# Four attention layers on one core: loads, projections and normalisation steps placed elsewhere within a unit, with other buffer counts

## The diff under test

- `moving` has five slots (four before) and `probs` a ring of two tiles (three before); two constants that lay in the third tile lie in `full`.
- The loads of the second third of the next unit are issued at tile 10 (15 before), and the row of maxima of its first third at tile 14 (15 before).
- The Q and K projections of heads 4 to 6 come at tiles 1, 3, 5, 7, 9 and 11, in the middle of a tile's pieces (at tiles 12 to 17, at their start, before). Their split into two parts on GpSimd and their stores follow them.
- In head 3 the statistics are taken at tiles 0 to 5, two a tile (one a tile at 0 to 11 before); the two small matmuls come at tiles 7 and 9 (12 and 15 before); the 18 dependent steps after them are laid one by one between the pieces of tiles 9 to 12; the two passes that write the normalised `xb` come at tiles 14 and 15 of head 3 (tiles 1 and 2 of head 4 before).
- The loads and stores of `xb` are cut in halves, which are issued after the row loads of tiles 9 and 10 of the same heads (before: one transfer ahead of tile 0's row load); the weights come at tile 11.

```diff
-RING = 3
+RING = 2
-SLOTS = 4
+QK_AT = 1
+SLOTS = 5
...
         elif s + 1 < STAGES and j == 3:
-            late = [("gn", s + 1, 0), None, None, ("gn", s + 1, 1)]
+            plan[u][7][4].append(("gn", s + 1, 0))
+            plan[u][9][2].append(("gn", s + 1, 1))
         elif s + 1 < STAGES and 4 <= j < 7:
-            late = [("qk", s + 1, j - 4, g) for g in range(NB)]
+            for g in range(NB):
+                plan[u][QK_AT + 2 * g][3].append(("qk", s + 1, j - 4, g))
...
-                if j == 0:
-                    sp.wait_ge(for_dve, place["v", s, QT // 2 - 1] + 1)
-                    x_load(s - 1 if s else 1)
-                    if s % 2 and s + 1 < STAGES:
-                        sp.wait_ge(dve_read, place["v", s, QT // 2 - 1] + 1)
-                        weights((s + 1) // 2)
...
-                if j == 3 and s:
-                    x_store(s - 1)
-                if u == UNITS - 4:
-                    sp.wait_ge(x_stored, 16 * (STAGES - 1))
-                    x_load(STAGES - 1)
...
+                    if j == 0 and t in (9, 10):
+                        sp.wait_ge(for_dve, place["v", s, QT // 2 - 1] + 1)
+                        x_load(s - 1 if s else 1, t - 9)
+                    if j == 0 and t == 11 and s % 2 and s + 1 < STAGES:
+                        sp.wait_ge(dve_read, place["v", s, QT // 2 - 1] + 1)
+                        weights((s + 1) // 2)
+                    if j == 3 and t in (9, 10) and s:
+                        x_store(s - 1, t - 9)
+                    if u == UNITS - 4 and t in (9, 10):
+                        sp.wait_ge(x_stored, 32 * (STAGES - 1))
+                        x_load(STAGES - 1, t - 9)
...
+                    if t == 14 and 0 <= u + 1 < UNITS:
+                        top_load(u + 1, 0)
...
+                    if t == 10 and 0 <= u + 1 < UNITS:
+                        slot_load(u + 1, 1)
                     if t == 15 and 0 <= u + 1 < UNITS:
-                        slot_load(u + 1, 1)
-                        top_load(u + 1, 0)
                         top_load(u + 1, 1)
                     if t == 16 and 0 <= u + 1 < UNITS:
                         slot_load(u + 1, 2)
                         top_load(u + 1, 2)
-                    if s + 1 < STAGES and 4 <= j < 7 and t >= 14:
-                        qk_store(s + 1, j - 4, t - 14)
-                    if s + 1 < STAGES and 5 <= j < 8 and t < 2:
-                        qk_store(s + 1, j - 5, t + 4)
+                    if s + 1 < STAGES and 4 <= j < 7 and t > QK_AT and (t - QK_AT) % 2 and t - QK_AT < 2 * NB:
+                        qk_store(s + 1, j - 4, (t - QK_AT) // 2)
...
             for u in range(-2, UNITS):
                 s, j = divmod(u, HEADS) if u >= 0 else (-1, -1)
+                projecting = s + 1 < STAGES and 4 <= j < 7
+                if projecting:
+                    for g in range(3):
+                        split(s + 1, j - 4, g)
                 if u >= 1:
                     normalise(u - 1)
+                if projecting:
+                    split(s + 1, j - 4, 3)
                 if u + 2 < UNITS:
                     for r in range(NB):
+                        if projecting and r in (1, 3):
+                            split(s + 1, j - 4, 4 + r // 2)
                         low(u + 2, r)
-                if s + 1 < STAGES and 4 <= j < 7:
-                    for g in range(NB):
-                        split(s + 1, j - 4, g)
+                elif projecting:
+                    split(s + 1, j - 4, 4)
+                    split(s + 1, j - 4, 5)
...
                         if s + 1 < STAGES and j == 3:
-                            if i == 1 and t < 12:
-                                last = stat(s + 1, t)
-                            if i == 0 and t == 12:
+                            if i in (1, 3) and t < NB:
+                                last = stat(s + 1, 2 * t + i // 2)
+                            if i == 0 and t == NB:
                                 aggregate(s + 1, last)
...
-                        if s + 1 < STAGES and j == 4 and i == 3 and t in (1, 2):
-                            normalise(s + 1, t - 1)
+                        if s + 1 < STAGES and j == 3:
+                            k = 6 * (t - 9) + i - 3
+                            if 0 <= k < 18:
+                                linked()
+                                group_scale(k)
+                            if i == 3 and t in (14, 15):
+                                linked()
+                                normalise(s + 1, t - 14)
```

More of the change, by code:

```diff
@@ L171, in build @@
         c_keys, c_max = probs[:, 0, :], probs[:, 1, :]
-        c_tab = probs[:, 2, 0:LAYERS * 2 * TBW].rearrange("p (l d k) -> p l d k", l=LAYERS, d=2)
-        c_tabl = probs[:, 2, 1024:1024 + LAYERS * 2 * TBW].rearrange("p (l d k) -> p l d k", l=LAYERS, d=2)
+        c_tab = full[:, 0:LAYERS * 2 * TBW].rearrange("p (l d k) -> p l d k", l=LAYERS, d=2)
+        c_tabl = full[:, 1024:1024 + LAYERS * 2 * TBW].rearrange("p (l d k) -> p l d k", l=LAYERS, d=2)
         work = ctx.enter_context(nc.psum_tensor("work", [P, 8, 512], F32))
@@ L239, in _, with x_load, x_store @@
         def _(sp):
-            def x_of(s):
+            def x_load(s, m):
                 l, b = divmod(s, IMAGES)
                 src = a["x"] if l == 0 else x_dram
[L243 to L252, removed]
+                sp.dma_start(xb[:, m, :], src[m * HALF:(m + 1) * HALF, b * N:(b + 1) * N]).then_inc(x_in, 16)
+            def x_store(s, m):
+                sp.wait_ge(dve_read, place["fin", s, NB - 1, m] + 1)
+                dst = (x_dram if s + IMAGES < STAGES else a["out"])[m * HALF:(m + 1) * HALF]
+                sp.dma_start(dst[:, (s % IMAGES) * N:(s % IMAGES + 1) * N], xb[:, m, :]).then_inc(x_stored, 16)
             def weights(l):
@@ L376, in _ @@
                 sp.dma_start(dst, a[name]).then_inc(const_in, 16)
-            x_load(0)
+            x_load(0, 0)
+            x_load(0, 1)
             weights(0)
@@ L460, in _ @@
                 ao_load(STAGES - 1, g)
-            x_store(STAGES - 1)
-            sp.wait_ge(x_stored, 16 * STAGES)
+            x_store(STAGES - 1, 0)
+            x_store(STAGES - 1, 1)
+            sp.wait_ge(x_stored, 32 * STAGES)
         @block.gpsimd
@@ L596, in stat @@
                 else:
-                    dve.wait_ge(x_in, 16 * (s + 1))
+                    dve.wait_ge(x_in, 32 * (s + 1))
                 return dve.bn_stats(stats[:, m, g, :], xb[:, m, g * BLK:(g + 1) * BLK])
@@ L613, in group_mean, with group_scale, linked @@
                 dve.tensor_tensor(gv[:, :], gt[:, :], mv[:, :, 1], ALU.add).then_inc(gn_ready, 1)
[L615 to L625, removed]
+            def group_scale(k):
+                if k == 0:
+                    step = dve.tensor_scalar(gr[:, :].bitcast(I32), gv[:, :].bitcast(I32), -0.5, SEED, ALU.mult, ALU.add)
+                elif k == 17:
+                    step = dve.scalar_tensor_tensor(out=gn[:, :], in0=gm[:, :], scalar=-1.0, in1=gr[:, :],
+                                                    op0=ALU.mult, op1=ALU.mult)
+                elif k % 4 == 1:
+                    step = dve.tensor_tensor(gt[:, :], gr[:, :], gr[:, :], ALU.mult)
+                elif k % 4 == 2:
+                    step = dve.tensor_tensor(gt[:, :], gt[:, :], gv[:, :], ALU.mult)
+                elif k % 4 == 3:
+                    step = dve.tensor_scalar(gt[:, :], gt[:, :], -0.5, 1.5, ALU.mult, ALU.add)
+                else:
+                    step = dve.tensor_tensor(gr[:, :], gr[:, :], gt[:, :], ALU.mult)
+                links[0] += 1
+                step.then_inc(gn_link, 1)
+            def linked():
+                dve.wait_ge(gn_link, links[0])
             def normalise(s, m):
                 if s >= 2:
-                    dve.wait_ge(x_stored, 16 * (s - 1))
+                    dve.wait_ge(x_stored, 32 * (s - 1))
                 dve.tensor_scalar(xb[:, m, :], xb[:, m, :], gr[:, m:m + 1], gn[:, m:m + 1], ALU.mult, ALU.add)\
@@ L643, in consume @@
                     if g == 0 and m == 0:
-                        dve.wait_ge(x_in, 16 * (s + 3 if s + 1 < STAGES else STAGES + 2))
+                        dve.wait_ge(x_in, 32 * (s + 3 if s + 1 < STAGES else STAGES + 2))
                     xs = xb[:, m, g * BLK:(g + 1) * BLK]
@@ L652, in consume @@
                     else:
-                        group_scale(bank)
+                        links[0] += 1
+                        dve.tensor_scalar(gv[:, :], bank[0:HALF, 0:2], EPS, None, ALU.add).then_inc(gn_link, 1)
+                        linked()
                         dve.sem_inc(dve_read, 1)
@@ L704, in _ @@
                             if item == ("gn", 0, 1):
+                                for k in range(18):
+                                    group_scale(k)
+                                    linked()
                                 normalise(0, 0)
```

## What the kernel has to compute

```python
def attention_layer(x, qkv_w, qkv_b, proj_w, proj_b, rel_pos_h, rel_pos_w):   # per image
    q, k, v = split(x @ qkv_w + qkv_b)                 # 12 heads, 16 channels, S = 2304
    attn = (q * 16 ** -0.5) @ k.T
    rel_h = einsum('bhwc,hkc->bhwk', r_q, Rh)
    rel_w = einsum('bhwc,wkc->bhwk', r_q, Rw)
    attn = softmax(attn + rel_h[:, :, :, :, None] + rel_w[:, :, :, None, :])
    return (attn @ v) @ proj_w + proj_b

x = x + L0(_gn(x));  x = x + L1(_gn(x));  x = x + L2(_gn(x));  x = x + L3(_gn(x))
```

## Baseline

| | |
|---|---|
| median of 3 runs | 7275.24 us (7269.46 to 7281.24) |
| the profiled execution's own time | 7286.74 us |
| its span | 7285.0 us |
| PE busy | 6943.9 us, 95% |
| DVE busy | 5490.2 us, 75% |
| ACT busy | 4652.3 us, 64% |
| POOL busy | 931.5 us, 13% |
| mean granted clock of TensorE | 0.978 of full speed |
| DMA | 1013.72 MB, mean 139 GB/s |

### Profiler output for the unedited kernel

The page is one execution under the profiler, slowest core; times in us unless marked ns, Lnnn a source line. Parts: engine busy times, 40 slices in busy tenths (PEclk is TensorE's granted clock), DMA queues, the critical chain, the costliest instruction groups (busy, mean ns, idle before and its releaser), DMA issues.

```text
span 7285.0 us, 139171 instructions
## 1 busy us (share of the span) xinstructions
PE 6943.9 (95%) x53600; PEld 4318.7 (59%) x53600; DVE 5490.2 (75%) x10165; ACT 4652.3 (64%) x10033; POOL 931.5 (13%) x967
## 2 busy tenths in 40 slices
PE   6999999999999999999999999999999999999998
PEld 4655656556565565656656566565665656656654
DVE  5776777767777677877878778787777877777773
ACT  2666666666666666666666666666666666666665
POOL 2111111120101101011101111111101021111110
PEclk8999999999999999999999999999999999999999
DMA  5566566556665666656666656666566665566664
GB/s 142 128 138 146 134 139 145 140 141 139 137 152 131 151 130 146 144 133 145 131 147 143 147 137 140 139 152 142 130 141 137 149 145 138 132 146 143 137 135 95
DMA packets 306018, 1013.72 MB, mean 139 GB/s; under 512 B 107152, under 2 KB 196688, under 8 KB 215632
## 3 DMA queue, kind: packets, MB, share of 16 engines
q1 hardware_dynamic: 305360, 1004.81, 60.8%
HBM read 745.26 MB, written 255.69 MB: 137 GB/s over the span
## 4 chain that ended last, share of the span: by engine, by line
PE 88%; DMA 4%; DVE 3%; issue 2%; SPq 2%; POOL 1%; ACT 1%; POOLq 0%; ACTq 0%; DVEq 0%
PE work L759 29%; PE work L750 25%; PE work L829 25%; PE work L775 4%; DMA qk_scratch<-back 2%; DMA moving<-rel_scratch 2%; PE work L813 2%; PE work L794 1%; DVE mpart L639 1%; PE work L802 1%; SPq L372 1%; PE work L781 0%; POOL back L491 0%; ACT back L557 0%; DVE xb L630 0%
## 5 line engine op out<-in xcount | busy, mean ns | idle before, releaser
L639 DVE TENSOR_REDUCE mpart<-work 128x1 f32<-128x512 f32 (+1 forms) x8640 | 5087.1, 632 | 1490.7 <-PE work L759 1472.8
L535 ACT ACTIVATE probs<-work 128x512 f32<-128x512 f32 (+1 forms) x8640 | 4045.6, 558 | 927.5 <-PE work L750 910.4
L750 PE MATMUL work<-moving,keys 113*128 113x512 f32 (+1 forms) x8640 | 3433.3, 398 | 233.7 <-issue 96.1
L759 PE MATMUL work<-mkeys,hi 128*128 128x512 f32 (+1 forms) x8640 | 3472.9, 403 | 32.0 <-DVEq L654 19.3
L759 PEld LDWEIGHTS work<-mkeys,hi 128*128 128x128 f32 x8640 | 1660.5, 192 | 1183.8 <-DVE mpart L639 834.9
L750 PEld LDWEIGHTS work<-moving,keys 113*128 113x128 f32 x8640 | 1657.9, 192 | 778.4 <-ACT probs L535 199.1
L829 PE MATMUL work<-probs,vall 128*17 128x288 f32 x27648 | 2047.7, 415 | 0.0
L829 PEld LDWEIGHTS work<-probs,vall 128*17 128x17 f32 x27648 | 642.0, 97 | 801.7 <-ACT probs L535 226.9
L476 POOL TENSOR_TENSOR full<-full,hi 128x384 f32<-128x384 f32 x576 | 579.7, 1007 | 1662.1 <-DVE hi L682 1662.1
L518 ACT ACTIVATE full<-work 48x384 f32<-48x384 f32 x576 | 279.1, 485 | 642.3 <-PE work L775 642.3
L481 POOL TENSOR_TENSOR rden<-oraw,rden 128x576 f32<-128x576 f32 x96 | 136.2, 1418 | 4167.0 <-DMA rden<-inverse_scratch 4167.0
(11 more groups left out here) (42 smaller groups left out, 633.2 us busy)
## 6 DMA issues: line engine op xcount, KB each, us to landing
moving<-rel_scratch SPq DMA_DIRECT2D x1728, 144.0 KB
moving<-qk_scratch SPq DMA_DIRECT2D x288, 576.0 KB
rel_scratch<-hi SPq DMA_DIRECT2D x192, 432.0 KB, 5.5
rel_scratch<-full SPq DMA_DIRECT2D x192, 432.0 KB, 5.7
moving<-rel_scratch SPq DMA_DIRECT2D x288, 288.0 KB
image<-qk_scratch SPq DMA_DIRECT2D x384, 144.0 KB, 3.2
keys<-qk_scratch SPq DMA_DIRECT2D x192, 288.0 KB, 4.9
qk_scratch<-split_hi SPq DMA_DIRECT2D x144, 192.0 KB, 2.7
```

The source lines that it names most:

```text
L535: act.activation(probs[:, tile % RING, lo:up], bank[:, 0:up - lo], ACT.Exp).then_inc(act_read, 1)
L639: dve.tensor_reduce(mpart[:, u % 2, q, m:m + 1], bank[:, 0:MSPLIT[m][1] - MSPLIT[m][0]], AX.X, ALU.max)\
L750: pe.matmul(bank[:, 0:up - lo], tile_of(keys[0:K_ROWS, u % 2, :], c, third), moving[0:K_ROWS, slot_of(u, third)[0], lo:up], start=True, st ...
L759: pe.matmul(bank[:, 0:up - lo], hi[:, u % 2, q * P:(q + 1) * P], mkeys[:, u % 2, lo:up], start=True, stop=True).then_inc(for_dve, 1)
```

## Expected

TensorE, busy 95% of the span, was taken as the bound, so only its stops and their lost clock count: 205 us stops + 80 clock - 5 VectorE = 280, so 7275 - 280 = 6995 us, range 6905 to 7110 us.

## Measured

Change in run time: -3.7%.

| | before | after |
|---|---|---|
| median | 7275.8 us (4 runs) | 7005.5 us (7002.1 to 7008.7, 4 runs) |
| profiled execution: own time, span | 7286.74 us, 7285.0 us | 7003.42 us, 7001.6 us |
| PE busy | 6943.9 us (95%) | 6841.4 us (98%) |
| DVE busy | 5490.2 us (75%) | 5486.4 us (78%) |
| mean granted clock | 0.978 | 0.989 |

The ratio is 0.9629, 95% interval 0.9612 to 0.9645. Predicted were 6995 us.

A forecast was written before the change was run, and what follows sets the result against it.

The forecast's parts named there:

- The stops: TensorE's waits at unit starts, projections, row loads and the 18-step chain: most should go, 90 + 70 + 30 + 15 = 205 us.
- The start of a unit: Waits called "issue" ahead of the scores, 96.1 us, read as tile 1 needing a slot loaded only from tile 15: 90 us gained.
- The projections: TensorE's 80.5 us behind ScalarE's copy of Q and K projections, which waits for GpSimd's split and the stores: 70 us gained.
- The row loads: 52.2 us waiting for `moving`'s rows, about 12 at program start, the rest `xb` transfers queued ahead: 30 us gained.
- The prediction's strongest counter-case: Tile 10's slot load delays row loads: two stops mid-unit in all 96 units, about 7467 us; thought unlikely, 0.03 for slower.
- The chain of 18 steps: TensorE's 19.3 us of waits at the chain in head 3, which interleaving the steps should take: 15 us gained.
- The clock: Behind some 60 stops the granted clock falls, about 1.7 us lost each: about 100 us more, of which 80 counted.
- The ring of two costing nothing: At `probs`: no cost, as TensorE already orders the product with V two tiles back before the scores that would overwrite it.
- VectorE's 5 us: In head 3, two statistics a tile and the normalising passes in the same head: 5 us charged as a cost.

## Afterwards

### Why the prediction was right, and the term of it that was not

The change made the kernel 270 us faster, 7275.8 to 7005.5 us; predicted were 280 us and 6995 us. Which parts would pay was right but for one; that the sum came within 10 us is in part luck. The stops gave 177 us and not 205, and 23 us of the gain are in neither the stops nor the clock.

**What bounds.** The prediction took TensorE as the bound and counted only its stops and the clock lost behind them, as no matmul is taken away. This held: of 283 us of span, 177 us are fewer waits of TensorE (326.5 to 149.3 us over all its waits) and 83 us are less clock lost (mean granted clock 0.978 to 0.989). The main cause is two of the change's parts. The loads of the next unit's second third were issued too late for the second tile; with the fifth slot, these loads at tile 10 and the first third's row of maxima a tile earlier (the ring of two came with them), done alone on the kernel before, it takes 7121 us, 160 us less. And the Q and K projections, one a tile, ran ahead of the stores of their split parts; put back alone in the changed kernel, with their splits and stores, they cost 142 us (7147.1 us).

**The start of a unit, 90 us expected.** The profile called these stops "issue", and the prediction read them as late loads of the second third. All 96.1 us, in 47 places, went. With these loads alone put back to tile 15, 80 stops with 137.1 us returned, now named as the row of maxima that is issued behind them, and the kernel took 7094.4 us, 89 us more.

**The projections, 70 us expected.** The prediction took ScalarE's copy of the Q and K projections to wait for GpSimd's split and the stores. The 80.5 us of stops behind that copy went. GpSimd's waits for stores fell from 419.1 to 8.6 us, and with the projections put back both returned (78.4 and 383.2 us).

**The row loads, 30 us expected: the step that failed.** The prediction counted the halving of the transfers of `xb` (the image's activations) and their move to tiles 9 and 10 as a gain of 30 us; the stops at row loads rose instead by 21.5 us, from 52.2 us in 9 places to 73.7 us in 17. It had also put some 12 of the 52.2 us down to the start of the program; in the trace all nine stand in units that load `xb`, the first with 4.6 us. Both parts are good alone: the halves at tiles 9 and 10 on the kernel before left 0.8 us of such stops (7208.8 us, 69 us less), and the slot load at tile 10 alone even lowered them to 28.6 us. Together they collide: in heads 0 and 3 about 2.7 MB are issued within three tiles, SyncE comes to the row loads late, they land behind the large transfers (one took 11.5 us), and TensorE waits up to 6.1 us. With the transfers of `xb` put back whole at the unit's start the kernel took 6942.7 us, 63 us less than as changed. The prediction's strongest counter-case came near: that the slot load at tile 10 would hold back row loads, but by itself and in every unit. By itself it did not; 16 of the 17 stops came in the units with `xb`. The meeting took back about a fifth of the 333 us that the other parts brought.

**The chain of 18 steps, 15 us expected.** These are the dependent steps of the group normalisation in head 3. Their 19.3 us of stops went, but the chain put back in a row cost just 9 us (7014.9 us), no more than the runs leave open: 13.2 us of stops came back, and 11.1 us went at the row loads that follow.

**The clock, 80 us expected, 83 us found, but not by the mechanism as counted.** The prediction took 1.7 us of lost clock behind each of some 60 stops, from one stop of 2.35 us, and counted 80 of the 100 us. In the kernel before, the four kinds of stops were 98, not 60, and the 10 us behind them lost 113 us, 1.2 us a stop: 0.8 us behind each of the 47 at the start of a unit (27 of them kept a granted clock of 1.00), 1.2 us behind the 35 at the projections, about 2 us and more behind the longer ones at row loads and the chain. In the changed kernel 33 us were still lost, behind the 17 stops at row loads. The 83 us were near the 80 since two errors met: too few stops, each priced too high.

**The small terms.** The ring of two costing nothing agrees with ScalarE's waits, which name no product with V; it was not tried by itself. VectorE's 5 us do not show: TensorE waited 8.5 us for its maxima before and 8.6 us after.

### What to carry to other kernels

When several transfers are moved into slack, add up what one queue is given per tile around each new place: of two moves that alone gained 69 and 160 us, the first cost 63 us where it met the second. A stop that the profile calls "issue" can be a late transfer; moving the load alone, and seeing whether the stop goes, told here. Stops at the end of a chain (store, GpSimd, ScalarE, TensorE) went here when their source was mended, by spacing the projections to what the stores could take.

### What the runs showed of the hardware

The clock does not fall behind every short stop. Three windows from the kernel before: the first two behind a stop of 2.35 us that ended at 908.68 us are in the earlier trace rows, with 0.54 and 0.89; this one is behind a stop of 1.7 us that ended at 978.1 us:

```profile
978.10:981.10 3.00, 3.00 (x25) 1.92 (x25) 2.30 (x4) 2.34 (x5) 0.00 (x0) 1.00 0.88 158
```

Length does not decide alone: behind one of 2.3 us at 1801.8 us the clock stayed at 1.00, and behind one of 1.9 us at 1123.5 us it was 0.83 over 10 us. So the price of a stop is best taken from many of them. In the 10 us behind them, the 80 stops that came back with the late slot loads (137.1 us, 1.7 us each) lost about 56 us of clock, and 47 of them none. The 21 that came back with the projections (78.4 us, 3.2 to 5.4 us each) lost 48 us, and none of them kept a clock of 1.00. By the stop that is 0.7 and 2.3 us; by the microsecond of stop it is 0.4 and 0.6 us.

Large transfers delay small ones that are issued behind them. A load of half of `xb` (864 KB) takes 7.8 us in the median from issue to landing in the changed kernel, and the whole one (1728 KB) 12.7 us where it was put back. Behind both halves and a slot load, a row load of 144 KB took 11.48 us and cost TensorE 6.1 us. Its plan gave it three tiles of lead; of these 8.6 us (1255.3 to 1263.9 us) SyncE had used 3.3 us before it issued it.
